# A quantised attention's opening in a Trainium2 decoder kernel: the first key split in halves, its stack transposed in two parts, two weight loads moved to the third head

## The chip, the cores and the metric

The kernel runs on one core of a Trainium2 chip. The metric is the device time of one execution in microseconds (us). The kernel before took 2128.28 us, the median of three runs (2122.81 to 2129.34). Of the core's engines, TensorE (PE) multiplies, VectorE (DVE) and ScalarE (ACT) work on its results, GpSimd (POOL) works from SBUF alone, and SyncE (SP) issues most DMAs.

## The reference

The program is two decoder layers, each self-attention, cross-attention and feed-forward with residual and layer norm, on 2 sequences of 512 tokens of width 512. The change lies in layer 0's cross-attention, which quantises queries, keys, values and probabilities and gives them back in float:

```python
def _fq_sym(x, axis):
    s = jnp.max(jnp.abs(x), axis=axis, keepdims=True) / 127.0
    s = jnp.maximum(s, 1e-08)
    return jnp.clip(jnp.round(x / s), -127.0, 127.0) * s
q = (x @ Wq + bq).reshape(1, B * N, H, hd)          # 1024 queries, 16 heads of 32
kv = (cond @ Wkv + bkv).reshape(1, -1, 2, H, hd)    # 2048 keys
q, k, v = _fq_sym(q * scale, -1), _fq_sym(k, -1), _fq_sym(v, 2)
attn = softmax(einsum('bhqd,bhkd->bhqk', q, k))
attn = _fq_unsigned(attn, -1)                        # 0 to 255 by the row's maximum
out = einsum('bhqk,bhkd->bhqd', attn, v)
return out @ Wp + bp
```

The feed-forward layer behind it (`_L0_ffn_ref`) uses the weights A, B and W; A and B are the arrays `ff_a` and `ff_b` of the loads spoken of here.

## The kernel before, in words

One program is written out by hand for the five engines; each engine runs its list in order and waits on semaphores. The order of work in each list is the order of the code.

*Opening of the quantised attention.* TensorE makes the query product in 8 tiles of 128 rows (qa_q), the value product (qa_vl) and the key product in 16 tiles (qa_k). VectorE adds the bias to each query and key tile (L1016, L1031) and rounds it in `quantise` (L1001 to L1012): a maximum by head, a scale, its reciprocal, a product, a rounding by adding and taking off a large number, and a clip. Every one of these is a `step`, which waits for its own end. The queries' integers are qa_qint, the keys' qa_kint with the scale qa_sk. Behind the last key tile VectorE writes the negated query scales qa_nsq (L1035), whose semaphore qa_ints is what GpSimd waits for (L1586), and ScalarE and TensorE too. TensorE meanwhile turns the value integers and ScalarE copies them to qa_v (L1386).

*The stacks.* A key in float is integer times scale; to keep its precision in bf16 matmuls GpSimd splits it by `split_k` (L1598 to L1614) in five operations into high, middle and low parts, beside each other in qa_kt (four places of 32, the fourth zeroed by L1589). The queries are written three times side by side in qa_qrep (`repeat_q`, L1595). SP turns both by DMA transpose to qa_qa (L421, 8 blocks of 128) and qa_ka (L430, 16 blocks). `turn_q(0)` and `turn_k(0)` come behind SP's waits for all of the value, key and query products. One operation of the split writes the temporaries qa_t1 or qa_t2.

*The loop.* There are 128 units n: head h = n // 8 and query tile t = n % 8. For a unit TensorE makes scores over 2048 keys in four PSUM banks (two single, early and late, and one wide pair), VectorE takes their maxima and the bias qa_nb (L1064), ScalarE makes the exponentials as 8-bit integers in qa_r, singles first, then the wide pair (L1396). SP transposes qa_r to qa_words (L440, 8 blocks; three buffers, so ScalarE's unit n waits for the words of n - 3). GpSimd casts the words to qa_rt (L1622), TensorE multiplies them with the values five units later (L655). Between its casts GpSimd runs one step of the split of head h + 2 in each of the first five units of a head, `repeat_q` in the sixth, and in each unit with n % 4 = 2 `repeat_rz` (L1631), the repeated inverse of the sum, which TensorE transposes (L665) two units later ahead of its next scores. SP turns the stacks of the next head behind the words of a head's second unit (t = 1).

*The loads.* ff_a and ff_b, 2 MB each, go out on ScalarE's DMA queue (L1389, L1390) behind the value copies and qa_ints, ahead of the first exponential. They are used after the attention.

## Time and profile before

| | |
|---|---|
| median of 3 runs | 2128.28 us |
| the profiled execution | 2123.75 us, span 2121.8 us |
| PE busy | 1837.0 us (87%) |
| DVE busy | 1215.1 us (57%) |
| ACT busy | 889.2 us (42%) |
| POOL busy | 409.3 us (19%) |
| mean granted TensorE clock | 0.954 |

Times in the trace count from the span's start. The span is what the instructions cover, and the 2 us beside it belong to the execution. A row of the timeline merges like instructions that follow each other and gives start, length, engine, line of the kernel, output and input, their number, and in brackets the idle time ahead with what ended it. ACTq and SPq are the DMA queues of ScalarE and SyncE; the length in such a row is how long the issue held the queue, and the time to landing stands in the list of DMA issues.

### The profile page before, as it was taken

Reading aid. Unit: us, or ns where it says so; the run is one execution under the profiler, and the core shown is the slowest. Engines: PE = TensorE matmul, PEld = TensorE weight load, DVE = VectorE, ACT = ScalarE, POOL = GpSimd, SP = SyncE. Lnnn points to the kernel's source line nnn. Section 1 sums busy time; section 2 is a strip of 40 time slices with the busy share of each in tenths; the row PEclk is TensorE's granted clock in tenths of the full one; section 3 lists DMA queues with packets and bytes.
Section 4 is the critical chain, followed back from the end, with each engine's and each line's share of the span. In section 5 each row is a group of like instructions: output and inputs, shape, how many; then the busy total and the mean of one; then the engine's idle time right before and its main releaser. Section 6 shows DMA issues by size and latency. Waiting matters only on the chain.

```text
span 2121.8 us, 20784 instructions
## 1 busy us (share of the span) xinstructions
PE 1837.0 (87%) x6864; PEld 890.2 (42%) x6864; DVE 1215.1 (57%) x2599; ACT 889.2 (42%) x1719; POOL 409.3 (19%) x298
## 2 busy tenths in 40 slices
PE   7999989985666766678899868999989999979997
PEld 3466644431333333334444333333333333345885
DVE  1377746686788788885653734544542444333555
ACT  0177720115777677773111232444412444414552
POOL 1000020015676677652100100000000000003000
PEclk9999999996999899999999988999999999989999
DMA  7133210005544354431200111112100111310001
GB/s 283 30 76 76 61 80 0 0 28 130 96 101 104 80 100 104 100 85 30 110 0 1 64 30 31 34 45 73 38 19 1 45 45 34 131 40 1 1 1 40
DMA packets 209337, 124.48 MB, mean 59 GB/s; under 512 B 192848, under 2 KB 192976, under 8 KB 206416
## 3 DMA queue, kind: packets, MB, share of 16 engines
q1 hardware_dynamic: 208944, 118.97, 22.0%
q10 hardware_dynamic: 288, 4.19, 0.6%
q8 instruction: 55, 0.90, 0.2%
q14 instruction: 50, 0.41, 0.1%
HBM read 43.43 MB, written 2.10 MB: 21 GB/s over the span
## 4 chain that ended last, share of the span: by engine, by line
PE 64%; DVE 15%; issue 6%; POOL 5%; DMA 4%; ACT 4%; SPq 2%; POOLq 0%; DVEq 0%; ACTq 0%
PE psum L509 33%; PE psum L791 11%; PE psum L783 5%; PE psum L566 4%; POOL qa_rt L1622 3%; PE psum L765 3%; DMA qa_words<-qa_r 2%; ACT qa_r L1396 2%; PE psum L546 2%; DVE qa_mx L1057 2%; PE psum L555 2%; PE psum L618 1%; PE psum L665 1%; DVE x_tok L919 1%; DVE qa_mx L1051 1%
## 5 line engine op out<-in xcount | busy, mean ns | idle before, releaser
L1396 ACT ACTIVATE qa_r<-psum,qa_nb,qa_sq 128x1024 uint8<-128x1024 f32 (+1 forms) x299 | 320.3, 1076 | 128.1 <-DVE qa_nb L1064 127.6
L1206 DVE TENSOR_REDUCE ca_mx<-psum 128x1 f32<-128x512 f32 x256 | 173.1, 689 | 202.3 <-PE psum L765 202.3
L618 PE MATMUL psum<-qa_ka,qa_qa 96*128 96x512 bf16 x512 | 167.8, 417 | 133.3 <-ACT qa_r L1396 115.3
L1622 POOL CAST qa_rt<-qa_words 128x2048 bf16<-128x2048 uint8 x128 | 242.1, 1891 | 146.8 <-DMA qa_words<-qa_r 119.0
L791 PE MATMUL psum<-ca_e,ca_v 128*64 128x512 f32 x512 | 261.6, 613 | 0.0
L1532 ACT ACTIVATE ca_e<-psum 128x512 f32<-128x512 f32 x256 | 149.4, 597 | 231.9 <-PE psum L783 230.4
L1051 DVE TENSOR_REDUCE qa_mx<-psum 128x1 f32<-128x1024 f32 x128 | 156.1, 1220 | 16.5 <-PE psum L618 16.3
L1658 POOL TENSOR_TENSOR me_wgl<-me_wg,me_wgh 128x2048 fp32r<-128x2048 f32 x2 | 9.0, 4506 | 716.2 <-ACT me_wgh L1554 716.2
L655 PE MATMUL psum<-qa_rt,qa_v 128*32 128x256 bf16 x1024 | 144.6, 289 | 0.0
L783 PE MATMUL psum<-ca_qs,ca_ks 99*128 99x512 f32 x256 | 124.4, 487 | 2.3 <-ACT ca_e L1532 1.6
L618 PEld LDWEIGHTS psum<-qa_ka,qa_qa 96*128 96x128 bf16 x512 | 31.9, 100 | 223.6 <-ACT qa_r L1396 168.4
L655 PEld LDWEIGHTS psum<-qa_rt,qa_v 128*32 128x32 bf16 x1024 | 93.6, 101 | 70.3 <-issue 54.1
L1057 DVE TENSOR_REDUCE qa_mx<-psum 128x1 f32<-128x512 f32 x128 | 87.7, 685 | 60.8 <-PE psum L618 58.0
L765 PE MATMUL psum<-ca_ks,ca_qs 97*128 97x512 f32 x256 | 108.4, 428 | 6.4 <-DMA ca_qs<-ca_qp 2.0
L783 PEld LDWEIGHTS psum<-ca_qs,ca_ks 99*128 99x128 f32 x256 | 48.4, 189 | 147.8 <-ACT ca_e L1532 88.8
L791 PEld LDWEIGHTS psum<-ca_e,ca_v 128*64 128x64 f32 x512 | 54.3, 135 | 112.1 <-issue 97.9
L1358 ACT ACTIVATE sa_p<-sa_s,sa_nm 128x128 f32<-128x128 f32 (+3 forms) x128 | 72.0, 562 | 67.4 <-DVE sa_nm L991 65.8
L1045 DVE TENSOR_REDUCE qa_mx<-psum 128x1 f32<-128x512 f32 x128 | 87.1, 681 | 20.0 <-PE psum L618 20.0
L566 PE MATMUL psum<-sa_pt,sa_v 128*32 128x128 f32 x640 | 95.1, 281 | 1.3 <-ACT sa_pt L1366 1.3
L1328 DVE TENSOR_TENSOR me_u<-psum,me_rq 128x512 f32<-128x512 f32 x64 | 44.3, 692 | 68.3 <-ACT me_rq L1560 68.3
L991 DVE CUSTOM_DVE_ANT_0 sa_s<-psum,decay 128x128 f32<-128x128 f32 (+3 forms) x128 | 62.7, 490 | 32.0 <-PE psum L546 31.9
L665 PE MATMUL psum<-ident,qa_rzrep 128*32 128x128 f32 x256 | 40.8, 313 | 41.6 <-POOL qa_rzrep L1631 41.4
(242 smaller groups left out, 3052.7 us busy)
## 6 DMA issues: line engine op xcount, KB each, us to landing
ca_ks<-ca_kp SPq DMA_DIRECT2D x96, 128.0 KB, 2.3
ca_qs<-ca_qp SPq DMA_DIRECT2D x96, 64.0 KB, 2.0
sa_qs<-sa_high SPq DMA_DIRECT2D x32, 128.0 KB, 2.3
sa_ks<-sa_high SPq DMA_DIRECT2D x32, 128.0 KB, 2.3
qa_ctx<-in_ctx SPq DMA_DIRECT2D x1, 4096.0 KB, 13.8
ca_ctx<-in_ctx SPq DMA_DIRECT2D x2, 2048.0 KB, 10.4
me_w<-in_me_w SPq DMA_DIRECT2D x2, 2048.0 KB, 8.9
x_feat<-in_x_feat SPq DMA_DIRECT2D x2, 1024.0 KB, 7.9
```

Source lines behind the costliest of these rows:

```text
L509: ins = mm(o, a, b, start=(i == 0), stop=(i == len(lhs) - 1))
L566: ins = mm(bank(6 + b)[h % 4 * HD:h % 4 * HD + HD, t * P:(t + 1) * P], sa_v[:, b * TB + j, h * HD:(h + 1) * HD], sa_pt[:, n % 3, j * P:(j ...
L618: return mm(bank(b), qa_qa[0:3 * HD, h % 2, t, :], qa_ka[0:3 * HD, h % 2, k * 4:k * 4 + 4, :].rearrange("p a b -> p (a b)"), start=True, s ...
L655: ins = mm(bank(7)[o, j * 2 * P:(j + 1) * 2 * P], qa_v[:, k, h * HD:(h + 1) * HD], qa_rt[:, p % 3, k, :], start=(k == 0), stop=(k == KT - 1))
L765: mm(bank(n % 2), ca_qs[0:KA, j, t * P:(t + 1) * P], ca_ks[0:KA, j, c * 512:(c + 1) * 512], start=True, stop=True).then_inc(ca_s, 1)
L783: mm(bank(2 + n % 2), ca_ks[0:KE, j, k * P:(k + 1) * P], ca_qs[0:KE, j, :], start=True, stop=True).then_inc(ca_st, 1)
L791: mm(bank(4 + u % 2)[0:2 * HD, :], ca_v[:, k, h // 2, h % 2 * HD:h % 2 * HD + 2 * HD], ca_e[:, n % 4, :], start=(k == 0), stop=(k == KB - ...
L1051: v.tensor_reduce(qa_mx_at(n, 1), psum[:, b:b + 2, :].rearrange("p a b -> p (a b)"), AX_X, ALU.max).then_inc(qa_max, 1)
L1206: v.tensor_reduce(ca_mx[:, i // 2, i % 2:i % 2 + 1], bank(n % 2), AX_X, ALU.max).then_inc(ca_max, 1)
L1396: return s.activation(qa_r[:, n % 3, key:key + keys], scores, ACT.Exp, bias=qa_nb[:, h % 2, t:t + 1], scale=qa_sq[:, t, h:h + 1], accum_ou ...
L1532: s.activation(ca_e[:, n % 4, :], bank(2 + n % 2), ACT.Exp).then_inc(ca_exp, 1)
L1622: g.tensor_copy(qa_rt[:, p % 3, :, n % 2 * P:(n % 2 + 1) * P].rearrange("p (b j) q -> p b j q", j=2), qa_words[:, n % 3, :, :].bitcast(U8) ...
```

## The change

It has six parts, made together.

1. **Earlier start.** GpSimd waits no longer for qa_ints but for the queries' last tile (qa_qint_made) and the values' integers (qa_v_q), then zeroes and repeats head 0's queries. The last operation of `quantise` now signals its tile (`made`) and is no `step` any more.
2. **Head 0's split in halves.** `split_k` takes a range of key tiles. Its first five operations run on tiles 0 to 7 once these are rounded, five more on tiles 8 to 15 after the last.
3. **Two transposes.** SP turns head 0's stack in two transposes of 8 blocks. Counts on qa_kt_made and qa_ka_in follow.
4. **Buffers.** qa_kt becomes two: qa_kt0 at R + 66, where qa_os and qa_rzrep were, qa_kt1 at WA + 28; these two go to WA + 24 and WA + 26. (WA to WA + 32 holds the context until the last key product.) qa_kt1 is zeroed after that product.
5. **Small moves.** The negated scales go ahead of the value rounding, the zeroing of qa_zp stands right behind the keys, and TensorE's wait for qa_ints goes.
6. **The loads.** ff_a and ff_b are issued behind the wide exponential of unit 16, the first of the third head.

```diff
-        qa_os = at("qa_os", R + 66, [P, 512])
-        qa_rzrep = at("qa_rzrep", R + 68, [P, 2, TB, HD])
+        qa_os = at("qa_os", WA + 24, [P, 512])
+        qa_rzrep = at("qa_rzrep", WA + 26, [P, 2, TB, HD])
...
-        qa_kt = at("qa_kt", WA + 24, [P, 2, KT, 4, HD], BF16)
+        qa_kt = [at("qa_kt0", R + 66, [P, KT, 4, HD], BF16), at("qa_kt1", WA + 28, [P, KT, 4, HD], BF16)]
...
             turn_q(0)
-            turn_k(0)
+            for half in range(2):
+                sp.wait_ge(qa_kt_made, half + 1)
+                sp.dma_start_transpose(qa_ka[:, 0, half * 8:(half + 1) * 8, :],
+                                       qa_kt[0][:, half * 8:(half + 1) * 8, :, :].rearrange("p t a b -> p (t a b)")
+                                       ).then_inc(qa_ka_in[0], 16)
...
-            pe.wait_ge(qa_ints, 1)
...
-                step(v.tensor_scalar(dst, x3, 127.0, -127.0, ALU.min, ALU.max))
+                v.tensor_scalar(dst, x3, 127.0, -127.0, ALU.min, ALU.max).then_inc(made, 1)
...
+            v.tensor_scalar(qa_nsq[:, :, :], qa_sq[:, :, :], -1.0, None, ALU.mult).then_inc(qa_ints, 1)
...
-                quantise(qa_x1[:, t % 2, :], t, 1.0, qa_sk[:, t, :], qa_rk[:, t, :], qa_kint[:, t, :, :])
-
-            v.tensor_scalar(qa_nsq[:, :, :], qa_sq[:, :, :], -1.0, None, ALU.mult).then_inc(qa_ints, 1)
+                quantise(qa_x1[:, t % 2, :], t, 1.0, qa_sk[:, t, :], qa_rk[:, t, :], qa_kint[:, t, :, :], qa_kint_made)
+
+            v.memset(qa_zp[:, :, :, :], 0.0).then_inc(qa_zp_zero, 1)
...
-            act.dma_start(ff_a[:, :, :], dram["ff_a"]).then_inc(ff_load, 16)
-            act.dma_start(ff_b[:, :, :], dram["ff_b"]).then_inc(ff_load, 16)
...
+                if n == 2 * TT:
+                    act.dma_start(ff_a[:, :, :], dram["ff_a"]).then_inc(ff_load, 16)
+                    act.dma_start(ff_b[:, :, :], dram["ff_b"]).then_inc(ff_load, 16)
...
-            pool.wait_ge(qa_ints, 1)
-            pool.wait_ge(qa_k, KT)
-            g.memset(qa_qrep[:, :, 3, :], 0.0)
-            g.memset(qa_kt[:, :, :, 3, :], 0.0)
+            pool.wait_ge(x_turned[0], TT)
...
-            def split_k(h, i):
-
-                ints = qa_kint[:, :, h, :]
-                scale = qa_sk[:, :, h].unsqueeze(2).broadcast_to([P, KT, HD])
-                high, mid, low = (qa_kt[:, h % 2, :, j, :] for j in range(3))
+            def split_k(h, i, tiles):
+
+                ints = qa_kint[:, tiles, h, :]
+                scale = qa_sk[:, tiles, h].unsqueeze(2).broadcast_to([P, tiles.stop - tiles.start, HD])
+                high, mid, low = (qa_kt[h % 2][:, tiles, j, :] for j in range(3))
+                t1, t2 = qa_t1[:, tiles, :], qa_t2[:, tiles, :]
                 if i == 0:
                     if h >= 2:
-                        pool.wait_ge(qa_ka_in[h % 2], 16 * (h // 2))
-                    step(g.tensor_tensor(qa_t1[:, :, :], ints, scale, ALU.mult))
+                        pool.wait_ge(qa_ka_in[h % 2], 16 * (h // 2 + (h + 1) % 2))
+                    step(g.tensor_tensor(t1, ints, scale, ALU.mult))
                 elif i == 1:
                     step(g.tensor_tensor(high, ints, scale, ALU.mult))
                 elif i == 2:
-                    step(g.tensor_tensor(qa_t2[:, :, :], qa_t1[:, :, :], high, ALU.subtract))
+                    step(g.tensor_tensor(t2, t1, high, ALU.subtract))
                 elif i == 3:
-                    step(g.tensor_tensor(mid, qa_t1[:, :, :], high, ALU.subtract))
+                    step(g.tensor_tensor(mid, t1, high, ALU.subtract))
                 else:
-                    g.tensor_tensor(low, qa_t2[:, :, :], mid, ALU.subtract).then_inc(qa_kt_made, 1)
+                    g.tensor_tensor(low, t2, mid, ALU.subtract).then_inc(qa_kt_made, tiles.stop // 8 - tiles.start // 8)
...
+            pool.wait_ge(qa_qint_made, TT)
+            pool.wait_ge(qa_v_q, FT)
+            g.memset(qa_qrep[:, :, 3, :], 0.0)
+            g.memset(qa_kt[0][:, :, 3, :], 0.0)
             repeat_q(0)
-            for i in range(5):
-                split_k(0, i)
+            for half in range(2):
+                pool.wait_ge(qa_kint_made, 8 * (half + 1))
+                for i in range(5):
+                    split_k(0, i, slice(half * 8, half * 8 + 8))
+            pool.wait_ge(qa_k, KT)
+            g.memset(qa_kt[1][:, :, 3, :], 0.0)
             repeat_q(1)
             for i in range(5):
-                split_k(1, i)
+                split_k(1, i, slice(0, KT))
```

GpSimd's list at the opening. Before, from the attention's first memset to the first cast of words (qa_kt is the stack's source, qa_t1 and qa_t2 the temporaries):

```order
L1588 MEMSET qa_qrep_100 128x8x32 [waits qa_k,qa_ints]
L1589 MEMSET qa_kt_105 128x32x32
L1595 COPY qa_qrep_100<-qa_qint_93 128x8x96
L1606 TENSOR_TENSOR qa_t1_106<-qa_kint_91,qa_sk_109 128x512
L1608 TENSOR_TENSOR qa_kt_105<-qa_kint_91,qa_sk_109 128x16x32 [waits pool_step]
L1610 TENSOR_TENSOR qa_t2_107<-qa_t1_106,qa_kt_105 128x512 [waits pool_step]
L1612 TENSOR_TENSOR qa_kt_105<-qa_t1_106,qa_kt_105 128x16x32 [waits pool_step]
L1614 TENSOR_TENSOR qa_kt_105<-qa_t2_107,qa_kt_105 128x16x32 [waits pool_step]
L1595 COPY qa_qrep_100<-qa_qint_93 128x8x96 [waits qa_qa_in0]
```

And now:

```order
L1639 MEMSET qa_qrep_100 128x8x32 [waits qa_v_q,qa_qint_made,x_turned0]
L1640 MEMSET qa_kt0_105 128x16x32
L1597 COPY qa_qrep_100<-qa_qint_93 128x8x96
L1609 TENSOR_TENSOR qa_t1_107<-qa_kint_91,qa_sk_110 128x256 [waits qa_kint_made]
L1611 TENSOR_TENSOR qa_kt0_105<-qa_kint_91,qa_sk_110 128x8x32 [waits pool_step]
L1613 TENSOR_TENSOR qa_t2_108<-qa_t1_107,qa_kt0_105 128x256 [waits pool_step]
L1615 TENSOR_TENSOR qa_kt0_105<-qa_t1_107,qa_kt0_105 128x8x32 [waits pool_step]
L1617 TENSOR_TENSOR qa_kt0_105<-qa_t2_108,qa_kt0_105 128x8x32 [waits pool_step]
L1609 TENSOR_TENSOR qa_t1_107<-qa_kint_91,qa_sk_110 128x256 [waits qa_kint_made]
...
L1617 TENSOR_TENSOR qa_kt0_105<-qa_t2_108,qa_kt0_105 128x8x32 [waits pool_step]
L1647 MEMSET qa_kt1_106 128x16x32 [waits qa_k]
L1597 COPY qa_qrep_100<-qa_qint_93 128x8x96 [waits qa_qa_in0]
```

The second half's operations are those of the first again. Memset, queries and the first half stand ahead of the last rounding; head 1 follows as before.

SP's list around the two stacks of head 0. Before:

```order
L375 DMA qa_ctx_84<-in_ctx 128x8192 [waits sa_scored,sa_lin]
L421 DMA_TRANSPOSE qa_qa_94<-qa_qrep_100 128x8x128 [waits qa_q,qa_qrep_made,qa_k,qa_vl]
L430 DMA_TRANSPOSE qa_ka_95<-qa_kt_105 128x16x128 [waits qa_kt_made]
L440 DMA_TRANSPOSE qa_words_97<-qa_r_96 128x8x128 [waits qa_exp_wide] x2
L421 DMA_TRANSPOSE qa_qa_94<-qa_qrep_100 128x8x128 [waits qa_qrep_made]
L430 DMA_TRANSPOSE qa_ka_95<-qa_kt_105 128x16x128 [waits qa_kt_made]
L440 DMA_TRANSPOSE qa_words_97<-qa_r_96 128x8x128 [waits qa_exp_wide]
```

And now:

```order
L376 DMA qa_ctx_84<-in_ctx 128x8192 [waits sa_scored,sa_lin]
L422 DMA_TRANSPOSE qa_qa_94<-qa_qrep_100 128x8x128 [waits qa_q,qa_qrep_made,qa_k,qa_vl]
L437 DMA_TRANSPOSE qa_ka_95<-qa_kt0_105 128x8x128 [waits qa_kt_made] x2
L445 DMA_TRANSPOSE qa_words_97<-qa_r_96 128x8x128 [waits qa_exp_wide] x2
L422 DMA_TRANSPOSE qa_qa_94<-qa_qrep_100 128x8x128 [waits qa_qrep_made]
L431 DMA_TRANSPOSE qa_ka_95<-qa_kt1_106 128x16x128 [waits qa_kt_made]
L445 DMA_TRANSPOSE qa_words_97<-qa_r_96 128x8x128 [waits qa_exp_wide]
```

The stack of 16 blocks became two of 8, each behind its half's split; the wait for all three products stays ahead of them.

ScalarE's list. Before, around the loads:

```order
L1382 ACTIVATE qa_vf_101<-psum,v_bias2_64 128x512 [waits qa_vl] x3
L1386 COPY qa_v_92<-psum 128x512 [waits qa_vt] x16
L1389 DMA ff_a_122<-in_ff_a 128x4096 [waits qa_ints]
L1390 DMA ff_b_123<-in_ff_b 128x4096
L1396 ACT_TABLE_LOAD [waits qa_nb_made]
L1396 ACTIVATE qa_r_96,qa_zp_119<-psum,qa_nb_118,qa_sq_108 128x1024 [waits qa_zp_zero]
L1396 ACTIVATE qa_r_96,qa_zp_119<-psum,qa_nb_118,qa_sq_108 128x1024
L1396 ACTIVATE qa_r_96,qa_zp_119<-psum,qa_nb_118,qa_sq_108 128x512 [waits qa_nb_made]
```

And now, around unit 16:

```order
L1398 ACTIVATE qa_r_96,qa_zp_120<-psum,qa_nb_119,qa_sq_109 128x1024 [waits qa_words_in0,qa_nb_made]
L1398 ACTIVATE qa_r_96,qa_zp_120<-psum,qa_nb_119,qa_sq_109 128x1024
L1398 ACTIVATE qa_r_96,qa_zp_120<-psum,qa_nb_119,qa_sq_109 128x512 [waits qa_words_in1,qa_nb_made]
L1398 ACTIVATE qa_r_96,qa_zp_120<-psum,qa_nb_119,qa_sq_109 128x512
L1398 ACTIVATE qa_r_96,qa_zp_120<-psum,qa_nb_119,qa_sq_109 128x1024
L1431 DMA ff_a_123<-in_ff_a 128x4096
L1432 DMA ff_b_124<-in_ff_b 128x4096
L1418 COPY qa_os_98<-psum 32x512 [waits qa_pv]
L1398 ACTIVATE qa_r_96,qa_zp_120<-psum,qa_nb_119,qa_sq_109 128x1024 [waits qa_words_in2,qa_nb_made]
```

The loads moved from ahead of unit 0 to behind unit 16's last exponential, ahead of the copy of an output (qa_os) and of unit 17.

## Rows read from the trace of the kernel before

**Rows 1.** The page, chain that ended last: shares of the span by engine.

```profile
PE 64%; DVE 15%; issue 6%; POOL 5%; DMA 4%; ACT 4%; SPq 2%; POOLq 0%; DVEq 0%; ACTq 0%
```

**Rows 2.** Timeline 469 to 490: start, length, engine, line, operation, [idle before].

```profile
469.67 0.43 DVE L1012 TENSOR_SCALAR qa_kint<-qa_x 128x512 bf16<-128x512 f32 x1
...
471.98 0.39 ACTq L1389 DMA_DIRECT2D ff_a<-in_ff_a  x1
...
472.49 2.03 SPq L421 DMA_TRANSPOSE qa_qa<-qa_qrep  x1
...
475.87 1.15 POOL L1612 TENSOR_TENSOR qa_kt<-qa_t,qa_kt 128x512 bf16<-128x512 f32 x1
477.10 1.15 POOL L1614 TENSOR_TENSOR qa_kt<-qa_t,qa_kt 128x512 bf16<-128x512 f32 x1
478.28 9.34 SPq L430 DMA_TRANSPOSE qa_ka<-qa_kt  x1
...
489.79 0.59 PE L618 MATMUL psum<-qa_ka,qa_qa 96*128 96x512 bf16 x1 [17.85 <-DMA qa_ka<-qa_kt]
```

**Rows 3.** DMA issues from 470 to 490: size, microseconds to landing.

```profile
ff_b<-in_ff_b ACTq DMA_DIRECT2D x1, 2048.0 KB, 14.7
qa_qa<-qa_qrep SPq DMA_TRANSPOSE x1, 15.4
qa_ka<-qa_kt SPq DMA_TRANSPOSE x1, 11.4
```

**Rows 4.** DMA issues of the whole span: median microseconds to landing.

```profile
qa_words<-qa_r SPq DMA_TRANSPOSE x128, 2.8
...
qa_ka<-qa_kt SPq DMA_TRANSPOSE x16, 3.7
```

**Rows 5.** Groups by line on POOL: count, busy, mean ns, idle before.

```profile
L1595 POOL COPY qa_qrep<-qa_qint 128x768 bf16<-128x768 bf16 x16 | 13.2, 826 | 9.7 <-DMA qa_qa<-qa_qrep 9.7
...
L1658 POOL TENSOR_TENSOR me_wgl<-me_wg,me_wgh 128x2048 fp32r<-128x2048 f32 x2 | 9.0, 4506 | 716.2 <-ACT me_wgh L1554 716.2
```

**Rows 6.** Timeline of DVE from 408 to 444, rounding of the keys.

```profile
408.17 1.23 DVE L1028 TENSOR_SCALAR x_feat<-qa_vf 128x2048 bf16<-128x2048 f32 x1
409.31 0.68 DVE L1031 TENSOR_TENSOR qa_x<-psum,qa_kb 128x512 f32<-128x512 f32 x1
...
443.06 0.43 DVE L1012 TENSOR_SCALAR qa_kint<-qa_x 128x512 bf16<-128x512 f32 x1
443.52 0.69 DVE L1031 TENSOR_TENSOR qa_x<-psum,qa_kb 128x512 f32<-128x512 f32 x1
```

**Rows 7.** Timeline 303 to 318, first layer norm, POOL beside DVE.

```profile
305.77 10.76 POOL L1581 TENSOR_TENSOR x_tok<-x_tok,qa_pb 128x512 f32<-128x512 f32 x8 [264.17 <-PE psum L108]
...
307.45 5.51 DVE L919 TENSOR_SCALAR x_tok<-x_tok,meanvar,rstd 128x512 f32<-128x512 f32 x4
```

**Rows 8.** Timeline of DVE at the end, last layer norm, POOL idle.

```profile
2114.29 1.92 DVE L919 TENSOR_SCALAR x_tok<-x_tok,meanvar,rstd 128x512 f32<-128x512 f32 x4
```

**Rows 9.** Timeline 550 to 586, units 16 to 21.

```profile
554.17 1.20 ACT L1396 ACTIVATE qa_r<-psum,qa_nb,qa_sq 128x1024 uint8<-128x1024 f32 x1
...
565.49 1.05 PE L655 MATMUL psum<-qa_rt,qa_v 128*32 128x256 bf16 x8
...
566.99 1.89 POOL L1622 CAST qa_rt<-qa_words 128x2048 bf16<-128x2048 uint8 x1 [2.21 <-issue]
...
568.82 0.29 POOL L1631 COPY qa_rzrep<-qa_rz 128x128 f32<-128x128 f32 x1
...
571.02 1.89 PE L655 MATMUL psum<-qa_rt,qa_v 128*32 128x256 bf16 x8
...
571.62 0.21 DVE L1064 TENSOR_SCALAR qa_nb<-qa_m,qa_nsq 128x1 f32<-128x1 f32 x1
```

**Rows 10.** Stretches: engines' busy time, then PEclk, DMA share, GB/s.

```profile
472.60:489.80 17.20, 0.01 (x1) 0.04 (x2) 0.00 (x0) 0.00 (x0) 7.18 (x7) 0.57 0.99 290
489.80:516.00 26.20, 17.84 (x46) 4.60 (x47) 19.92 (x38) 16.86 (x30) 17.80 (x13) 0.50 0.42 90
```

14 lines of the change are left out of this document (7 added, 7 removed).

## Prediction

> **What bounds the kernel now.** I read the chain of waits first, then the timeline of the stretch it points at, then the DMA issues of that stretch. The chain runs through TensorE for 64% of the span [rows 1], so a change that touches no long stretch of TensorE can gain only where TensorE stands still. One such place is the opening of the quantised attention. There the last key tile is rounded at 470.10 (469.67 + 0.43), GpSimd splits head 0's keys until 478.25, the stack is transposed by DMA, and the first score matmul starts at 489.79 after 17.85 us of idle time that the trace puts down to qa_ka [rows 2]. The transpose took 11.4 us from issue to landing [rows 3]; its median over the 16 heads is 3.7 [rows 4]. What differs is the company. Two loads for the next layer, ff_a and ff_b of 2 MB each, were issued at 471.98 and the later of them landed at about 487.1 (471.98 + 0.39 + 14.7); qa_qa, issued at 472.49, needed 15.4 us and landed at 487.9, 15.9 us after the first load was issued [rows 2, 3]. So a small transpose that meets these loads lands when they do. All three pieces (last split, slow landing, loads) lie on the path, one after the other.
>
> **Part 1, the opening.** All of GpSimd's preparation except the second half of the split moves ahead of the last rounding. What stays behind the last tile:
> 1. Five operations on 256 columns instead of 512. The trace has none of that size. A 512-column one takes 1.15 us and the next starts 0.08 us behind its end [rows 2]; one of 2048 columns takes 4.51 [rows 5]; so 2.19 ns a column, 0.04 us fixed, and 0.59 us for 256. Five times (0.59 + 0.08) is 3.35 us.
> 2. One transpose of 8 blocks. The nearest row is the words transpose, also 8 blocks by the program's shapes: 2.8 us. Not below that, and not above the 3.7 of 16 blocks [rows 4]. I take 2.8. The query transpose and the first half are issued once the last key product is done (SP still waits for that ahead of all three), about 7 us before the last rounding, so they are out of the way.
> 3. 0.05 us for GpSimd's start, 0.13 for TensorE's.
> From 470.10 that gives 470.10 + 0.05 + 3.35 + 2.8 + 0.13 = 476.4, if the rounding itself keeps its time. It does not, for two reasons.
>
> The rounding's last step no longer waits for itself. With that wait the next tile's addition starts 0.03 us after the end (443.06 + 0.43 to 443.52); without it, an addition starts 0.09 us before the end of the operation ahead of it (408.17 + 1.23 to 409.31) [rows 6]. That is 0.12 us for each of 7 gaps between query tiles and 15 between key tiles, all on VectorE while it is the engine that is never waiting: 2.6 us earlier.
>
> Against it, GpSimd now works beside the rounding. Where it did so before, in the first layer norm, VectorE's four scalings took 5.51 us in step with GpSimd's additions; the same four took 1.92 us with GpSimd idle: 1.38 against 0.48 us each, 0.9 us lost on each operation that meets one [rows 7, 8]. Beside the rounding now stand two memsets (taken together as one copy, 0.83), one copy of 0.83 us [rows 5] and the first half's five operations of 0.59: 4.6 us at the most. The addition and the maximum that open a tile are of the kind that I assume not to meet GpSimd (no row shows it); at 0.69 us for the addition [rows 6] and as much for the maximum they shelter the first two of five; three meet the scalings, at up to 0.6 each: I take 1.9 us, bounds 0 and 4.6. The Trainium skill (SBUF — State Buffer, Who interferes with whom) says that VectorE in a two-port mode, or with two operands in SBUF, and GpSimd hold one pair of ports exclusively, so that the later one waits for the whole instruction; the trace agrees with its 5.51 against 1.92 us. By that rule alone the memsets could also stop the two-port roundings, which would put the sum nearer 4.6.
>
> So the first scores start at 476.4 - 2.6 + 1.9 = 475.7, 14.1 us earlier (with bounds 10.5 to 16). What is late next is V: its copies end by 472.6, since ScalarE and TensorE are idle from there [rows 10], so it doesn't bind. Head 1's split starts as soon as head 0's is done, as close to the first scores as before, so it isn't late either. The negated scales, 0.2 us, move into VectorE's wait for V's products and cost nothing. Moving buffers costs nothing. ScalarE's and TensorE's dropped waits were met long before.
>
> **Part 2, the loads in the third head.** They are issued behind unit 16's wide exponential (a unit is 128 queries of one head, eight to a head), which starts at 554.17 in the time of before [rows 9]. At the opening the loads were issued that close to the start of the last copy too. Their issue takes under 1 us of ScalarE's queue, while the exponential runs. But unit 16's words transpose follows 1.2 us later, and what met qa_qa at the opening now meets it: it lands about 15.9 us after the first load's issue, at 570.1, not 558.2. Three buffers of words and the lag of five units between scores and values absorb part. I follow GpSimd. From 570.1 it has the casts of units 16, 17 and 18 (1.89 us each), two steps of head 4's split between them (1.15), and the repeat of 1/z (0.29): 570.1 + 5.67 + 2.3 + 0.3 = 578.4. Before, that repeat ended at 569.11, and TensorE, in order behind it, did the sums' transpose and only then unit 21's scores, whose bias came at 571.62 [rows 9]. Delay: 9.2 us. On SP's queue, the words of unit 17 and head 3's two transposes (which at the opening held the queue for 9.34 us [rows 2]) stand ahead of unit 18's words; they land at about 575, before GpSimd asks at 576.2, so SP isn't the last. Everything behind unit 21 shifts by the same 9.2, since no later wait is for something outside the loop. Bounds: 0, if the words got through beside the loads; 12.6, if all of the opening's 15.4 - 2.8 passed on. I take 9.2. The Trainium skill (DMA: Bandwidth & Descriptors, Issuing engines are not separate DMA queues) says that DMAs of different engines run on the same 16 DMA engines and interleave; the trace agrees as far as the 15.4 us go.
>
> **Sum.** -14.1 + 9.2 = -4.9 us. Against the profiled execution of 2123.75 us (span 2121.8) that is 2118.9. The median of the runs shown, 2128.28, is 4.5 us above the profiled one; on its scale the forecast is 2123.4, 0.23% faster. A measurement of this kernel tells about 0.3% (6.4 us) from no change, so the forecast is within it.
>
> **The clock.** The granted clock was 0.57 in the idle stretch and 0.50 from 489.8 to 516.0 [rows 10]: the 1.2 GHz level. At it one unit's values took 1.89 us, against 1.05 at full [rows 9]. TensorE's idle time at the opening shrinks from 17.2 to about 3.8 us, and a new one of some 5 us appears before unit 21. Head 0's first five units have no values, so a better clock there gains at most 2 us. I set both to zero.
>
> **The rivals.**
> A: the loads are absorbed. For it: units 19 and 20 can be scored without words 16. Against it: the in-order chain above, and 15.4 us seen. If words 16 came through in about half of the 15.9, by 563, the delay is 0 to 5: a gain of 9 to 14 us, 2114 to 2119.
> B: the opening doesn't shorten as it says, because GpSimd and VectorE stop each other (4.6 us, not 1.9) and a half costs a whole transpose's 3.7: the gain is 14.1 - 2.7 - 0.9 = 10.5, the sum -1.3, 2127.
> C, the slower side: the stall before unit 21 drops the clock to 1.2 GHz and, as at the opening, it stays there, now in units that have values. Each unit then pays 1.89 - 1.05 = 0.84 us. The opening's 26.2 us are seven units at 3.5 us (five from 554.17 to 571.62) [rows 9]: 5.9 us, and the sum is +1.0, 2129.3. It takes six units to be slower at all, 14 to be slower by 0.3%; over two heads, 16 units, it is +8.5, 2136.8. Against it: the full clock was back from 516, where values had begun.
>
> **How the numbers follow.** Forecast (delay 6 to 11) 0.52, alone 2120 to 2127; A 0.24; B 0.10; C 0.14. Faster by over 0.3%: A and the better third of the forecast, 0.40. Slower by over 0.3%: 0.07 of C. Within: 0.53. The range takes in A to its end and C to just beyond its middle: 2114 to 2132.
>
> **What would show it.** In the profile of the changed kernel: first score matmul 13 to 15 us earlier, five short GpSimd operations of 0.6 us behind the last rounding, a landing of 2.8 us; key tiles at 3.68 us, with one or two stretched; words of unit 16 landing 14 to 15 us after issue, and unit 21's bias some 26.6 us behind the start of unit 16's wide exponential, where it was 17.45. Wrong would be: words of unit 16 landing in under 8 us (A), or no gap ahead of unit 21.

## Result: 0.5% faster, about twice what was forecast

| | before | changed |
|---|---|---|
| median | 2127.06 us (6 runs) | 2116.63 us (6 runs) |
| lowest and highest | 2122.81, 2129.34 | 2110.88, 2119.85 |
| ratio, 95% interval | | 0.9953 [0.9934, 0.9971] |
| profiled execution, span | 2123.75, 2121.8 us | 2116.37, 2114.5 us |
| mean granted TensorE clock | 0.954 | 0.951 |

The changed kernel is 10.4 us faster (2127.06 - 2116.63), where 4.9 were forecast. The time lies inside the range of 2114 to 2132, but the likeliest case, within 0.3% of before, is not what came: faster by over 0.3% is. A second set of runs of the same kernel, told below, gave a smaller gain (0.9968), so the two sets together stand between 0.3 and 0.5%.

**The opening.** The timeline of the changed kernel, 463 to 475.5 (start, length, engine, line, operation; L1016 is the rounding's last operation, L1036 the addition that opens a tile, L1609 to L1617 the split, L437 head 0's two stack transposes, L622 the scores):

```profile
464.07 0.43 DVE L1016 TENSOR_SCALAR qa_kint<-qa_x 128x512 bf16<-128x512 f32 x1
464.41 0.68 DVE L1036 TENSOR_TENSOR qa_x<-psum,qa_kb 128x512 f32<-128x512 f32 x1
...
467.74 0.43 DVE L1016 TENSOR_SCALAR qa_kint<-qa_x 128x512 bf16<-128x512 f32 x1
...
468.25 0.63 POOL L1609 TENSOR_TENSOR qa_t<-qa_kint,qa_sk 128x256 f32<-128x256 bf16 x1 [26.54 <-DVE qa_kint L1016]
...
471.15 0.67 POOL L1617 TENSOR_TENSOR qa_kt<-qa_t,qa_kt 128x256 bf16<-128x256 f32 x1
...
474.71 1.01 PE L622 MATMUL psum<-qa_ka,qa_qa 96*128 96x512 bf16 x2 [3.83 <-DMA qa_ka<-qa_kt]
```

Its DMA issues from 437 to 476:

```profile
qa_ka<-qa_kt SPq DMA_TRANSPOSE x2, 2.7
qa_qa<-qa_qrep SPq DMA_TRANSPOSE x1, 2.8
```

The answering rows of before are [rows 2, 3]. The first scores start at 474.71, not 489.79: 15.08 us earlier. TensorE's wait is 3.83 us where it was 17.85. The key tile pitch is 3.67 us (467.74 - 464.07), and the addition now starts 0.09 us before the end of the rounding ahead of it, where it started 0.03 behind it [rows 6].

Not all of the 15.08 us belongs to the change: one execution reaches a given place up to some us sooner than another. Counted from the first query tile's addition, where the change begins (319.51 before, 319.14 now), the first scores come after 170.28 us before and after 155.57 now: 14.7 us. From the end of the last rounding to the first scores it is 6.54 us (468.17 to 474.71), and in five more executions with this opening and no loads in it the same to 0.01.

**The third head.** The timeline of the changed kernel, 533 to 567. Unit 16's bias is ready at 535.53; the loads go out beside its singles (L1625 is the cast of words, L1398 the exponentials, L1634 the repeat of 1/z, L669 its transpose):

```profile
535.79 0.41 ACTq L1431 DMA_DIRECT2D ff_a<-in_ff_a  x1
536.24 0.45 ACTq L1432 DMA_DIRECT2D ff_b<-in_ff_b  x1
...
537.30 1.20 ACT L1398 ACTIVATE qa_r<-psum,qa_nb,qa_sq 128x1024 uint8<-128x1024 f32 x1
...
550.92 3.74 POOL L1625 CAST qa_rt<-qa_words 128x2048 bf16<-128x2048 uint8 x2 [14.06 <-DMA qa_words<-qa_r]
550.95 1.20 ACT L1398 ACTIVATE qa_r<-psum,qa_nb,qa_sq 128x1024 uint8<-128x1024 f32 x1 [7.84 <-DMA qa_words<-qa_r]
...
552.30 1.03 PE L622 MATMUL psum<-qa_ka,qa_qa 96*128 96x512 bf16 x2 [7.61 <-ACT qa_r L1398]
...
555.75 1.89 POOL L1625 CAST qa_rt<-qa_words 128x2048 bf16<-128x2048 uint8 x1
...
558.73 1.89 POOL L1625 CAST qa_rt<-qa_words 128x2048 bf16<-128x2048 uint8 x1
...
560.56 0.30 POOL L1634 COPY qa_rzrep<-qa_rz 128x128 f32<-128x128 f32 x1
...
561.00 1.03 PE L669 MATMUL psum<-ident,qa_rzrep 128*32 128x128 f32 x8 [2.75 <-POOL qa_rzrep L1634]
...
563.32 0.21 DVE L1069 TENSOR_SCALAR qa_nb<-qa_m,qa_nsq 128x1 f32<-128x1 f32 x1
```

Its DMA issues from 530 to 560:

```profile
ff_a<-in_ff_a ACTq DMA_DIRECT2D x1, 2048.0 KB, 8.3
ff_b<-in_ff_b ACTq DMA_DIRECT2D x1, 2048.0 KB, 14.4
```

GpSimd stands still for 14.06 us and ScalarE for 7.84, both until words land at about 550.9. That is when ff_b lands too (536.24 + 0.45 + 14.4 = 551.1). The last row is unit 21's bias, 26.0 us behind the start of unit 16's wide exponential, where before it was 17.45 [rows 9].

**The ledger by heads.** A head's start is the bias (qa_nb) of its first unit. Lengths in us, worked out from these rows of each trace:

| kernel (profiled execution) | head 0 starts | head 0 | head 1 | head 2 | head 3 | heads 2 + 3 | span |
|---|---|---|---|---|---|---|---|
| before | 493.3 | 28.6 | 30.5 | 30.4 | 31.1 | 61.5 | 2121.8 |
| changed | 478.2 | 28.7 | 28.6 | 37.5 | 31.1 | 68.6 | 2114.5 |
| changed, again | 477.2 | 28.4 | 28.6 | 37.4 | 33.7 | 71.1 | 2112.3 |

Head 0 starts 15.1 us earlier, head 1 gives 1.9 more, heads 2 and 3 take 7.1 back: -15.1 - 1.9 + 7.1 = -9.9 behind the fourth head. The last unit of the last head is 7.3 us earlier (961.94 against 969.28), and so is the span. The heads in between, which the change doesn't touch, differ by up to 3 us either way. Behind the last unit the two take the same (1152.5 us), but the changed kernel's repeat takes 1161.7 there, though nothing differs: a span by itself says little of the change.

### The profile page after: what moved, and what is told of

The parts are those of the page before. It is cut to its first block, busy times and chain, and to the rows that moved or that the text cites. A ratio compares the mean times of both kernels' runs of the same rounds, so it can differ in the third digit from the quotient of the medians.

```text
span 2114.5 us, 20768 instructions
## 1 busy us (share of the span) xinstructions
PE 1843.9 (87%) x6864; PEld 892.6 (42%) x6864; DVE 1214.5 (57%) x2599; ACT 890.0 (42%) x1719; POOL 410.9 (19%) x304
## 4 chain that ended last, share of the span: by engine, by line
PE 64%; DVE 14%; issue 6%; POOL 4%; DMA 4%; ACT 4%; SPq 2%; POOLq 0%; DVEq 0%; ACTq 0%
PE psum L514 33%; PE psum L795 11%; PE psum L787 5%; PE psum L571 4%; PE psum L769 3%; DMA qa_words<-qa_r 3%; POOL qa_rt L1625 3%; ACT qa_r L1398 2%; PE psum L551 2%; DVE qa_mx L1062 2%; PE psum L560 2%; PE psum L622 1%; PE psum L669 1%; DVE x_tok L923 1%; PE psum L777 1%
## 5 line engine op out<-in xcount | busy, mean ns | idle before, releaser
L1398 ACT ACTIVATE qa_r<-psum,qa_nb,qa_sq 128x1024 uint8<-128x1024 f32 (+1 forms) x299 | 320.4, 1076 | 135.7 <-DVE qa_nb L1069 127.6
L622 PE MATMUL psum<-qa_ka,qa_qa 96*128 96x512 bf16 x512 | 171.2, 423 | 123.5 <-ACT qa_r L1398 119.6
L1625 POOL CAST qa_rt<-qa_words 128x2048 bf16<-128x2048 uint8 x128 | 242.3, 1893 | 154.8 <-DMA qa_words<-qa_r 130.3
L1056 DVE TENSOR_REDUCE qa_mx<-psum 128x1 f32<-128x1024 f32 x128 | 156.2, 1220 | 19.2 <-PE psum L622 18.9
L622 PEld LDWEIGHTS psum<-qa_ka,qa_qa 96*128 96x128 bf16 x512 | 31.7, 100 | 215.0 <-ACT qa_r L1398 173.0
L669 PE MATMUL psum<-ident,qa_rzrep 128*32 128x128 f32 x256 | 44.6, 333 | 38.6 <-POOL qa_rzrep L1634 38.5
```

The source lines that it names most:

```text
L622: return mm(bank(b), qa_qa[0:3 * HD, h % 2, t, :], qa_ka[0:3 * HD, h % 2, k * 4:k * 4 + 4, :].rearrange("p a b -> p (a b)"), start=True, s ...
L1056: v.tensor_reduce(qa_mx_at(n, 1), psum[:, b:b + 2, :].rearrange("p a b -> p (a b)"), AX_X, ALU.max).then_inc(qa_max, 1)
L1398: return s.activation(qa_r[:, n % 3, key:key + keys], scores, ACT.Exp, bias=qa_nb[:, h % 2, t:t + 1], scale=qa_sq[:, t, h:h + 1], accum_ou ...
L1625: g.tensor_copy(qa_rt[:, p % 3, :, n % 2 * P:(n % 2 + 1) * P].rearrange("p (b j) q -> p b j q", j=2), qa_words[:, n % 3, :, :].bitcast(U8) ...
```

## Experiments

All medians below stand beside runs of the kernel before on the same chip: 2125.21 us for the loads at the opening, alone, at the end and in two heads; 2124.71 for the sixteen pieces, the restored wait and the extra matmuls; 2123.25 for the two repeats at the end.

### The loads back at the opening

All else as changed; the loads stand where they stood before.

```diff
             act.wait_ge(qa_ints, 1)
+            act.dma_start(ff_a[:, :, :], dram["ff_a"]).then_inc(ff_load, 16)
+            act.dma_start(ff_b[:, :, :], dram["ff_b"]).then_inc(ff_load, 16)
...
-                if n == 2 * TT:
-                    act.dma_start(ff_a[:, :, :], dram["ff_a"]).then_inc(ff_load, 16)
-                    act.dma_start(ff_b[:, :, :], dram["ff_b"]).then_inc(ff_load, 16)
```

> The changed kernel with the two loads back at the opening, behind the value copies; everything else as changed. Theory L (the loads cost by what they meet: at the opening the last stack's transpose, in the third head unit 16's words): the loads are issued near 470.5, the second half's transpose near 471.8 meets them and lands near 485.5, so the first scores start near 485.7, 4 us ahead of the kernel before and 11 behind the changed one; head 2 keeps its 30.5 us. Time 3 to 5 us under the kernel before. Rival S (the split in halves is what shortens the opening, the loads hide beside it): first scores by 478, 12 us ahead of before, time 12 us or more under it.

Measured: 2119.24 us, ratio 0.9964 [0.9943, 0.9986]. From its timeline, 466 to 486, and its DMA issues, 460 to 490:

```profile
468.95 0.38 ACTq L1393 DMA_DIRECT2D ff_a<-in_ff_a  x1
...
469.78 0.67 POOL L1616 TENSOR_TENSOR qa_kt<-qa_t,qa_kt 128x256 bf16<-128x256 f32 x1
...
484.17 2.29 PE L622 MATMUL psum<-qa_ka,qa_qa 96*128 96x512 bf16 x5 [15.27 <-DMA qa_ka<-qa_kt]
...
qa_ka<-qa_kt SPq DMA_TRANSPOSE x2, 8.2
```

The split ends at 470.45 (469.78 + 0.67), earlier than in the changed kernel's trace, but the first scores start at 484.17, 9.5 us later than there: the second half's transpose waits out the loads, though it is of 8 blocks only (8.2 is the median of the two halves). This execution was 1.37 us ahead at the first query tile already (317.77 against 319.14), so the loads cost 10.8 us at the opening, as theory L had it (11). From there to the first scores it takes 166.40 us, 3.9 less than before (170.28), where L had 4. Heads 2 and 3 then take 59.7 us, not 68.6: 8.9 us, part of which is the clock (see below). Where the loads stand makes little difference. The times can't tell them apart: 0.9964 here, 0.9953 and 0.9968 for the changed kernel.

### The loads alone moved

The kernel before with part 6 of the change and nothing else of it.

```diff
-            act.dma_start(ff_a[:, :, :], dram["ff_a"]).then_inc(ff_load, 16)
-            act.dma_start(ff_b[:, :, :], dram["ff_b"]).then_inc(ff_load, 16)
...
+                if n == 2 * TT:
+                    act.dma_start(ff_a[:, :, :], dram["ff_a"]).then_inc(ff_load, 16)
+                    act.dma_start(ff_b[:, :, :], dram["ff_b"]).then_inc(ff_load, 16)
```

> The kernel before with only the two loads moved behind unit 16's wide exponential. Theory L: the stack of 16 blocks lands 3.7 us after issue, not 11.4, first scores at 482.1 (7.7 earlier); the third head becomes 7 us longer; time within 2 us of the kernel before. Rival P (the third head absorbs most of the loads): 5 to 7 us under the kernel before.

Measured: 2130.04 us, ratio 1.0021 [1.0, 1.0042]. Its timeline, 466 to 482, and its DMA issues, 465 to 485:

```profile
476.92 1.64 SPq L430 DMA_TRANSPOSE qa_ka<-qa_kt  x1
480.72 1.87 PE L618 MATMUL psum<-qa_ka,qa_qa 96*128 96x512 bf16 x4 [9.35 <-DMA qa_ka<-qa_kt]
...
qa_qa<-qa_qrep SPq DMA_TRANSPOSE x1, 2.8
qa_ka<-qa_kt SPq DMA_TRANSPOSE x1, 3.7
```

Without the loads the transpose of 16 blocks lands in 3.7 us, not 11.4 [rows 3], and the first scores come at 480.72, 9.1 us earlier than before. Of these, 1.3 were there at the first query tile (318.17 against 319.51), and 7.7 are the loads', as forecast. Heads 2 and 3 take 73.0 us against 61.5 and give 11.5 back, more than the 7 that were expected. The median is 4.8 us above before, where within 2 was expected. Moving the loads on its own brings nothing.

### The loads at the end of the attention

The loads go out when the words of the last unit have landed, ahead of the last output copy.

```diff
-                if n == 2 * TT:
-                    act.dma_start(ff_a[:, :, :], dram["ff_a"]).then_inc(ff_load, 16)
-                    act.dma_start(ff_b[:, :, :], dram["ff_b"]).then_inc(ff_load, 16)
             for hc in range(QC - 2, QC):
                 if hc == QC - 1:
+                    act.wait_ge(qa_words_in[(QT - 1) % 3], 16 * ((QT - 1) // 3 + 1))
+                    act.dma_start(ff_a[:, :, :], dram["ff_a"]).then_inc(ff_load, 16)
+                    act.dma_start(ff_b[:, :, :], dram["ff_b"]).then_inc(ff_load, 16)
```

> The changed kernel with the two loads behind the last words transpose, between the last two copies of an output on ScalarE's list; they land near 985 in a stretch where the first use is near 1010. Theory L: nothing meets them; the third head is 28.5 to 30.5 us instead of 37.5, time 7 us under the changed kernel, 17 to 18 under the kernel before. Rival R (the third head's loss is given back in later heads, since the units' stalls there have slack): no more than 3 us under the changed kernel.

Measured: 2109.84 us, ratio 0.9925 [0.9904, 0.9946]. Heads 2 and 3 take 62.1 us. The DMA issues of its stretch from 935 to 960:

```profile
ff_a<-in_ff_a ACTq DMA_DIRECT2D x1, 2048.0 KB, 8.6
ff_b<-in_ff_b ACTq DMA_DIRECT2D x1, 2048.0 KB, 13.1
qa_words<-qa_r SPq DMA_TRANSPOSE x4, 2.7
```

The loads land as slowly as ever, but no transpose is in flight beside them: the words keep 2.7 us. The repeat gave 2108.04 us, ratio 0.9936 [0.9914, 0.9958], and heads 2 and 3 of 64.5 us. Both times it is the fastest kernel of its set. It is 15.4 and 15.2 us under before, where 17 to 18 and 15 to 18 were expected.

### One load in each of two heads

```diff
                     act.dma_start(ff_a[:, :, :], dram["ff_a"]).then_inc(ff_load, 16)
+                if n == 3 * TT:
                     act.dma_start(ff_b[:, :, :], dram["ff_b"]).then_inc(ff_load, 16)
```

> The changed kernel with ff_a behind unit 16 and ff_b behind unit 24, 2 MB each. Each load alone takes some 6 to 8 us, unit 16's words then land about 8 us after issue. Theory T (ScalarE's wait for the third words buffer is what binds, with 11 us between issue and the exponential that needs the buffer, 7.3 of it behind the words' own issue): each load costs 0 to 1.5 us, sum 1 to 3 instead of 7.1, time 4 to 6 us under the changed kernel. Rival G (GpSimd's in-order chain of casts and the repeat of 1/z binds): each costs its full delay of 5 us less 1, sum 7 to 9, time as the changed kernel.

Measured: 2113.95 us, ratio 0.9943 [0.9922, 0.9964]. Its DMA issues from 530 to 575, and ScalarE's first exponential after ff_a:

```profile
544.13 1.20 ACT L1398 ACTIVATE qa_r<-psum,qa_nb,qa_sq 128x1024 uint8<-128x1024 f32 x1 [2.65 <-DMA qa_words<-qa_r]
...
ff_a<-in_ff_a ACTq DMA_DIRECT2D x1, 2048.0 KB, 9.4
ff_b<-in_ff_b ACTq DMA_DIRECT2D x1, 2048.0 KB, 9.2
```

A single load of 2 MB needs 9.4 us, and the words with it. ScalarE then waits 2.65 us, not 7.84. From unit 16's bias to unit 21's it takes 23.1 us, against 27.8 with both loads and 18.3 to 20.6 with none: half of the load costs about half of the delay. Head 3, with ff_b in it, takes 33.8 us, hardly more than the 33.5 and 33.7 it took in two kernels with no load there (31.1 at the least). Heads 2 and 3 take 67.7 us together, 6.2 over before (61.5) but 3.2 over one of the kernels with none. The times (2113.95 here, 2109.84 with the loads at the end) lie between theories T and G.

### Sixteen pieces

Each load in eight pieces of 256 KB, one behind each wide exponential of units 16 to 31 (the feed-forward's wait counts 272 accordingly).

```diff
-                if n == 2 * TT:
-                    act.dma_start(ff_a[:, :, :], dram["ff_a"]).then_inc(ff_load, 16)
-                    act.dma_start(ff_b[:, :, :], dram["ff_b"]).then_inc(ff_load, 16)
+                if 2 * TT <= n < 4 * TT:
+                    i, part = (n - 2 * TT) % 8, (n - 2 * TT) // 8
+                    if part == 0:
+                        act.dma_start(ff_a[:, i // 2, i % 2 * 512:i % 2 * 512 + 512],
+                                      dram["ff_a"][:, i // 2, i % 2 * 512:i % 2 * 512 + 512]).then_inc(ff_load, 16)
+                    else:
+                        act.dma_start(ff_b[:, i, :], dram["ff_b"][:, i, :]).then_inc(ff_load, 16)
```

> The changed kernel with the same 4 MB in sixteen pieces of 256 KB, one behind the wide exponential of each unit of the third and fourth heads. Theory L (a words transpose is late by as much as the loads in flight hold it, and about 4 us of lateness is absorbed): each piece holds one transpose for about 1 us, heads 2 and 3 keep 30 to 31 us each, and the time is that of the loads put last, some 6 us under the changed kernel. Rival Q (bytes cost wherever they meet transposes): each piece costs 0.5 us, sum 7 to 8, time as the changed kernel.

Measured: 2114.45 us, ratio 0.9943 [0.9922, 0.9964]. Its DMA issues from 535 to 604:

```profile
ff_a<-in_ff_a ACTq DMA_DIRECT2D x8, 256.0 KB, 3.3
ff_b<-in_ff_b ACTq DMA_DIRECT2D x8, 256.0 KB, 3.0
qa_words<-qa_r SPq DMA_TRANSPOSE x16, 3.3
qa_qa<-qa_qrep SPq DMA_TRANSPOSE x2, 4.0
qa_ka<-qa_kt SPq DMA_TRANSPOSE x2, 5.3
```

No words are held for long (median 3.3 us, against 2.8 [rows 4]), and yet heads 2 and 3 take 68.7 us. The loss isn't spread over the units: 16 to 19 keep their pitch (3.94, 3.13, 3.66 and 3.28 us, before 3.83, 3.13, 3.66 and 3.28). It lies in units 20, 24 and 28 (7.39, 6.72 and 7.93 us, before 5.32, 5.81 and 4.03), in which TensorE waits for GpSimd's repeat of 1/z, as in unit 28:

```profile
590.43 1.88 PE L669 MATMUL psum<-ident,qa_rzrep 128*32 128x128 f32 x8 [3.78 <-POOL qa_rzrep L1638]
```

Theory L, that about 4 us of lateness is absorbed, is out. Rival Q had the sum (7 to 8) but not the place.

Side by side, in us, from each profiled execution:

| kernel | loads in heads 2 and 3 | unit 16's bias to unit 21's | head 2 | head 3 |
|---|---|---|---|---|
| before | none | 19.2 | 30.4 | 31.1 |
| loads at the opening | none | 18.3 | 28.0 | 31.7 |
| loads at the end | none | 19.7 | 30.5 | 31.6 |
| loads at the end, again | none | 20.6 | 31.0 | 33.5 |
| changed | two in head 2 | 27.8 | 37.5 | 31.1 |
| changed, again | two in head 2 | 27.6 | 37.4 | 33.7 |
| two heads | one in each | 23.1 | 33.9 | 33.8 |
| sixteen pieces | eight in each | 21.4 | 32.6 | 36.1 |

Without loads the two heads take 59.7 to 64.5 us, with them whole 68.6 and 71.1, halved 67.7, in sixteen 68.7. The kernels without loads differ among themselves by 4.8 us, in units at the low clock, so whether dividing helps by some us is not shown; that it doesn't free the loads of cost is. The medians (2113.95, 2114.45) lie between the changed kernel's (2116.63, 2117.84) and those of the loads at the end (2109.84, 2108.04).

### The rounding waits for itself again

```diff
                 v.tensor_scalar(dst, x3, 127.0, -127.0, ALU.min, ALU.max).then_inc(made, 1)
+                dve.wait_ge(made, n_tile + 1)
```

> The changed kernel with the wait of the rounding's last operation for its own end put back. Theory G (the gap is worth 0.12 us a tile): key tiles where GpSimd idles take 3.80 us instead of 3.68, first scores at 477.3, 2.6 us later than in the changed kernel. Rival: the order of the moves (negated scales, zeroing) is what gained, the tiles keep 3.68 us and the first scores 474.7.

Measured in one run: 2127.32 us, so its time alone decides nothing. Its timeline, 455 to 478.5:

```profile
466.69 0.43 DVE L1016 TENSOR_SCALAR qa_kint<-qa_x 128x512 bf16<-128x512 f32 x1
...
470.49 0.43 DVE L1016 TENSOR_SCALAR qa_kint<-qa_x 128x512 bf16<-128x512 f32 x1
...
477.45 1.44 PE L622 MATMUL psum<-qa_ka,qa_qa 96*128 96x512 bf16 x3 [3.88 <-DMA qa_ka<-qa_kt]
```

The pitch is 3.80 again (470.49 - 466.69), against 3.67, and the first scores come 2.74 us later (477.45 - 474.71). From the first key tile's rounding to the last it takes 57.95 us here (412.54 to 470.49) and 56.16 in the changed kernel (411.58 to 467.74): 1.79 us for 15 gaps. The edit restores the wait in the query tiles too: from the first query addition to the first value product it takes 27.44 us (317.52 to 344.96), as before, and 26.56 in the changed kernel: 0.88 us. Together 2.67, where 2.6 was expected, and the rival, that the order of the moves made the gain, is out. The remaining 0.07 is chance: this execution began the query tiles 1.62 us sooner and lost 1.70 on value products that ran slower. What comes after the rounding takes the same time in both (6.53 and 6.54 us).

### Extra matmuls in the gap

To see what the low clock of head 0 costs, matmuls that nothing reads were added to the kernel with the loads at the end: two of 512 columns behind each of the 16 value transposes and nine behind the last, which keep TensorE busy until the first scores.

```diff
+            def warm(count, b):
+
+                for i in range(count):
+                    mm(bank(b), ident_bf[:, :], qa_vint[:, 0, 0:512], start=True, stop=True)
+
...
                 ins.then_inc(qa_vt, 1)
+                warm(2, 2)
+            warm(9, 2)
```

> The loads put last, and TensorE kept busy ahead of the first scores: two matmuls of 512 bf16 columns behind each of the 16 transposes of the values and nine more behind the last (extra work that nothing reads). Theory K (the low clock of the first head comes of the sparse work ahead of it and costs little): granted clock 1.0 until the first scores at the same time, then it falls in the first units, which hold few matmuls; time within 2 us of the loads put last. Rival W (the clock stays up): head 0 is 1.5 to 3 us shorter than 28.7, time 2 to 3 us under.

Measured: 2110.76 us, ratio 0.9932 [0.9906, 0.9958]; the same without them gave 0.9925 and 0.9936. The stretches from 463 to 501 of this kernel (busy time of PE, PEld, DVE, ACT and POOL, then granted clock, DMA share, GB/s), and behind them those of the changed kernel:

```profile
463.00:473.00 10.00, 9.95 (x88) 6.24 (x88) 5.47 (x14) 8.79 (x15) 3.83 (x7) 1.00 0.23 52
473.00:501.00 28.00, 17.58 (x55) 4.55 (x52) 19.66 (x37) 16.84 (x29) 19.39 (x15) 0.63 0.41 93
```

```profile
468.20:474.70 6.50, 2.34 (x16) 1.42 (x17) 0.05 (x1) 2.93 (x5) 6.06 (x9) 0.50 0.18 40
474.70:500.00 25.30, 16.92 (x47) 4.29 (x47) 19.04 (x35) 16.84 (x29) 16.36 (x13) 0.53 0.38 84
```

The gap itself is at full clock, but behind it the mean is 0.63 (0.57 from 473 to 501 in the same kernel without them), while head 0's first scores come one unit after the other (17.58 us busy of 28.00). Units 1 to 4 are at 0.50 as before and take the same 3.49, 3.16, 3.17 and 3.49 us. Head 0 takes 29.8 us, not 28.7, all of it in units 6 and 7, which had 1.00 in the changed kernel and 0.76 and 0.78 here; heads 0 and 1 together take 57.4 us, against 57.3, so what units 6 and 7 lost came back in head 1.

### Extra matmuls in the first units too

```diff
+                if n < LAG:
+                    warm(2, 7)
```

> As the one before, and two such extra matmuls in each of the first five units, between the early score and the wide pair. Theory K: clock 1.0 through head 0, but the first units are bound by VectorE's and ScalarE's 3.1 us a unit, so head 0 gains at most 1 to 2 us. Rival W: head 0 falls from 28.7 to 26 us or less, time 3 us under the loads put last. If the extra work is in the way: head 0 is longer than 28.7.

Measured: 2110.91 us, ratio 0.9933 [0.9912, 0.9955]. The granted clock from 473 to 501 rises to 0.70, not to the 1.00 that theory K expected: unit 0 had 0.91, units 1 to 4 still 0.50. Unit 0 took 4.30 us instead of 4.52, and head 0 took 29.7. The two extra matmuls took 1.06 us of TensorE in units 1 and 2, and units 1 to 4 kept their pitch within 0.1 us (3.50, 3.26, 3.16, 3.50): TensorE has that much to spare there even at 1.2 GHz, so it isn't what the others wait for. What the units would take at full clock was not seen, but for unit 0.

### The changed kernel again

The same kernel, to see how far two sets of runs differ, beside the repeat with the loads at the end.

> The changed kernel again, beside the loads put last on the same chip. Theory L: 5 to 8 us slower than that one, 8 to 11 faster than the kernel before. Rival R (later heads give the loads' loss back): within 3 us of it.

Measured: 2117.84 us (12 runs), ratio 0.9968 [0.9954, 0.9982]: 5.4 us under before, where 8 to 11 were expected.

> The loads put last again, for its time beside the changed kernel's. Theory L: 15 to 18 us faster than the kernel before, ratio 0.992 to 0.993. Rival R: 10 to 12 faster, ratio 0.995.

Measured: 2108.04 us (6 runs), ratio 0.9936 [0.9914, 0.9958], 9.8 us under the changed kernel on the same chip (2117.84 - 2108.04), so rival R (within 3 us) is out; theory L had 5 to 8. Their profiled spans differ by 9.0 (2112.3 and 2103.3); 6.6 of it are heads 2 and 3 (71.1 and 64.5), and 2.4 was there at the start of head 0 (477.2 and 474.8) and is not the loads'.

## Why the prediction was right, and where it was not

**The opening: its mechanism right, one term mis-sized.** Forecast 475.7, measured 474.71; 14.1 us earlier against 15.1. Its terms:
- *Five half operations:* 0.59 us each was forecast, 0.63 and 0.67 were measured. From the first to the end of the last they take 3.57 us (471.82 - 468.25), not 3.35.
- *A transpose of 8 blocks:* 2.8 forecast, 2.7 measured.
- *No wait of the rounding for itself:* 2.6 us forecast. The value products start 1.25 us earlier (345.70 against 346.95), of which 0.37 was there before the first query tile (319.14 against 319.51) and is not the change's: 0.88 for the query gaps. The 15 key gaps give 0.13 each, 1.93 us. Together 2.81.
- *GpSimd beside the rounding:* this is the term that was mis-sized. 1.9 us was taken, and 1.26 came: 1.06 in tile 8, whose rounding ends 4.73 us behind that of tile 7 where the others take 3.67, and 0.20 in the first tile, beside the copy. These are the rows of the changed kernel from 437 to 442:

```profile
439.22 0.67 POOL L1613 TENSOR_TENSOR qa_t<-qa_t,qa_kt 128x256 f32<-128x256 f32 x1
439.29 0.63 DVE L1010 TENSOR_SCALAR qa_sk<-qa_sm 128x16 f32<-128x16 f32 x1
...
440.24 0.94 DVE L1013 SCALAR_TENSOR_TENSOR qa_x<-qa_x,qa_rk 128x512 f32<-128x512 f32 x1
440.72 1.00 POOL L1617 TENSOR_TENSOR qa_kt<-qa_t,qa_kt 128x256 bf16<-128x256 f32 x1
...
441.22 0.78 DVE L1015 TENSOR_SCALAR qa_x<-qa_x 128x512 f32<-128x512 f32 x1
```

The same three VectorE operations take 0.17, 0.69 and 0.43 us in the undisturbed tile of 463 to 467. They lose 0.46, 0.25 and 0.35, which is the 1.06. So three operations meet GpSimd, as forecast, and lose 0.35 each rather than 0.6. Rival B, with 4.6 us here and 3.7 for the transpose, is out. That the addition and the maximum shelter the first two of five came true: L1036 and L1008 kept 0.68 and 0.69 beside them. The Trainium skill (SBUF — State Buffer, Who interferes with whom) has the later engine wait for the whole instruction of the other; the 0.46 agrees, since L1010 started 0.07 behind a GpSimd operation of 0.67 and ended with it. The other two lost less than waiting for GpSimd's end would cost: 0.25 and 0.35, where by the ends in these rows (440.64 and 441.72) it would be 0.40 and 0.50. The prediction's 4.6 with the memsets beside the roundings was not tested: both memsets ran beside L1036 and L1008 alone (408.29 to 409.07), which they didn't lengthen.

The four add up to what the rounding's end shows: 0.37 + 2.81 - 1.26 = 1.92, and it ends 1.93 us earlier (468.17 against 470.10). Without the 0.37 of another origin the change made the opening 14.7 us shorter.

**The loads: mechanism right, size partly.** Words landed with the loads, 15.1 us behind the first load's issue (550.9 - 535.79) where 15.9 was forecast, and unit 21's bias came 8.6 us late (26.0 - 17.45), forecast 9.2. Three steps of it were off:
- *The casts behind the landing* were counted as those of units 16, 17 and 18. There were four (two at 550.92, then 555.75 and 558.73). Unit 15's words had been issued just ahead of the loads and were caught as well: of the words in this stretch the slowest took 15.5 us. The two split steps between them took 1.07 us each. So from landing to the end of the repeat it took 9.9 us, not 8.3. What hid this is that the loads were issued 1.5 us before the wide exponential began (535.79 against 537.30), and landed 0.8 us sooner.
- *Which engine is last.* GpSimd's chain was named. ScalarE's wait for a buffer of words, 7.84 us for unit 19, was passed by as part of what the buffers absorb; TensorE stood still for 7.61 us on it at 552.30, and for GpSimd's repeat only 2.75 more at 561.00. Both end within the same delay, so the sum hardly depends on it.
- *"Everything behind unit 21 shifts by the same"* failed, and by the clock. Of the 8.6, 1.5 were returned in the next unit, from unit 21's bias to unit 22's: before, it had a stretch at the low clock in it, now it has none. Heads 2 and 3 lost 7.1, not 9.2. These are the two units, before and then changed (columns as above):

```profile
571.62:576.22 4.60, 4.25 (x21) 1.82 (x18) 3.02 (x7) 2.48 (x4) 4.54 (x4) 0.76 0.17 40
```

```profile
563.32:566.44 3.12, 2.30 (x16) 0.93 (x13) 3.01 (x7) 2.48 (x4) 3.06 (x3) 1.00 0.01 3
```

So the loads' own cost was forecast better than the heads show: 8.6 us of delay against 9.2.

The rival in which the loads are absorbed needed words of unit 16 to land by half of the 15.9 us; they did not. Its gain of 9 to 14 us was reached all the same, by other ways, and the prediction was in luck there: its own mechanism was given 2120 to 2127, and the range that took in 2116.63 reached down to 2114 for this rival alone.

**What was left out.** Head 1 took 28.6 us, not 30.5: 1.9 us that stood in no term. The prediction set the clock to zero: that is the term that failed. It had priced the clock for head 0's first units and for the stall alone. The windows of heads 1 and 2 in the changed kernel, and of head 1 before:

```profile
506.90:535.50 28.60, 18.92 (x115) 9.00 (x112) 24.66 (x46) 21.56 (x38) 21.92 (x17) 1.00 0.47 101
535.50:573.10 37.60, 23.44 (x115) 10.53 (x112) 24.40 (x47) 22.01 (x40) 20.95 (x16) 0.82 0.73 189
```

```profile
521.90:552.40 30.50, 20.38 (x115) 9.37 (x112) 24.46 (x48) 21.55 (x38) 21.87 (x17) 0.94 0.46 95
```

The 1.9 us lie in units 12 and 13: 5.85 and 4.43 us at 0.86 and 0.80 before, 5.03 and 3.27 at 1.00 now. Over heads 1 to 14 of all twelve traces, 43 heads had a granted clock of 1.00 and took 27.6 to 29.0 us; 52 had 0.94 or 0.95 and took 29.4 to 31.7, but for three at 28.1 to 28.3. Head 1 had 1.00 in the changed kernel, its repeat, both kernels with the loads at the end, those with divided loads, and the first with extra matmuls, and 0.94 before, with the loads at the opening, with the loads alone moved, with the wait restored, and with extra matmuls in the units. Why a given head gets a stretch at 1.2 GHz and another doesn't isn't settled: the extra matmuls changed which heads had it, and the medians (2110.76, 2110.91) show no gain by it. The change may well have brought head 1 its clock, since all six executions with the new opening, no loads in it and nothing else altered there had 1.00 and both with the old one 0.94; what links the two isn't shown. The same effect, in the heads behind the fourth, goes with the ledger's -9.9 becoming -7.3 at the end: head 4 took 28.0 us at 1.00 before and 30.7 at 0.89 now.

**The slower rival (C)** had the stall drop the clock for many units that have values. The stall came, but only the first values behind it took 1.89 us; the next, 3.4 us later, took 1.05, and units 20 to 23 were at 1.00:

```profile
553.26 1.89 PE L659 MATMUL psum<-qa_rt,qa_v 128*32 128x256 bf16 x8
...
556.66 1.05 PE L659 MATMUL psum<-qa_rt,qa_v 128*32 128x256 bf16 x8
```

**Sum by the trace:** -15.1 (-14.1 forecast), +8.6 for the loads (+9.2), -1.5 and -1.9 for the clock in the third head and in head 1 (0): -9.9 against -4.9 at the fourth head's end. Of the 5 us of difference 1.0 is the opening (0.4 of it from ahead of the change), 0.6 the loads, 3.4 the clock. What no single set of runs settles is how much of the measured 10.4 us is the change: the repeat gave 5.4 (2123.25 - 2117.84), close to the forecast, and the intervals of the two ratios overlap from 0.9954 to 0.9971. Their profiles show the same opening and the same loss in the third head; where the two sets differ isn't shown.

**Where the gain comes from.** Not from moving the loads: alone it gave 1.0021, and left out it gave 0.9964. It comes from what shortens the opening besides them: the rounding's waits (2.8 us), the half split and the half transpose. With the loads still at the opening these are worth 3.9 us (170.28 - 166.40 from the first query tile to the first scores), since the second half's transpose waits for the loads; with the loads out of it they are worth 7.0 (162.55 in the kernel with the loads alone moved, 155.57 in the changed one). The loads' move carried a cost of 8 to 11 us from the opening to the third head, where it was 7 to 9. Placed where no transpose waits, they leave the whole of the opening's gain: 0.9925 and 0.9936.

## What to carry to other kernels

A large load beside small transposes holds them until it has landed: two loads of together 15 us cost 7 to 11 us wherever transposes were on the path. Dividing the loads didn't free them of that cost, and by how much it lessened it isn't settled, so look for a stretch where no transpose is in flight, and count those already issued as caught. When a stall is taken away by moving its cause, work out what the cause does at the new place first, since here the two were worth nearly the same. A single profiled execution can be us ahead or behind for reasons of its own, so measure from the last place that the change doesn't touch. Waits of an engine for its own last operation are worth removing on an engine that is always busy: 0.13 us each was 2.8 us here.

## What the runs showed of the hardware

- Transposes from SBUF to SBUF of 256 KB (words) that take 2.8 us alone landed up to 15.5 us after issue beside two loads of 2 MB, also when issued ahead of the loads. The Trainium skill (DMA: Bandwidth & Descriptors, Issuing engines are not separate DMA queues) says that DMAs started by ScalarE, SyncE or GpSimd run on the same 16 DMA engines and interleave there; the trace agrees, and shows that the bytes are not shared evenly, since 256 KB landed at 550.9 and the last of the 4 MB beside it at 551.1.
- In pieces of 256 KB, one to a unit, the same loads raised the words' landing only from 2.8 to 3.3 us, and heads 2 and 3 still took 68.7 us, against 59.7 to 64.5 without loads, the loss lying in the three units in which TensorE waited for GpSimd.
- Keeping TensorE busy through the gap (9.95 of 10.00 us at a granted clock of 1.00) did not keep the clock up behind it: 0.63 over the next 28 us, with units 1 to 4 at 0.50.
- The same unit's work took 4.60 us at a granted clock of 0.76 and 3.12 at 1.00.
- GpSimd beside VectorE cost VectorE 1.26 us over two memsets, a copy and five operations of 256 columns: 0.20 to 0.46 for each operation that met one, where the layer norm's lost 0.9 [rows 7, 8]. One of the five GpSimd operations was stretched too, to 1.00.
